# Cross-attention on one core: key tiles in pairs, projections at the end of a pair

### Which function is being tuned?

```
# per batch; heads in 4 groups of 4
q = x @ Wq (+ bq);  k = ctx @ Wk (+ bk);  v = ctx @ Wv (+ bv)
att = einsum('bhqd,bhkd->bhqk', q, k) * D ** -0.5       # 256 queries x 1601 keys, all visible
y   = einsum('bhqk,bhkd->bhqd', softmax(att, axis=-1), v)
out = residual + concat_heads(y) @ Wo (+ bo)
```

### What was edited?

Tiles are taken in pairs (0,1), (2,3), ... (8,9); tiles 10, 11 and 12 keep the order of before. At an even tile q of a pair TensorE now computes the scores of q + 1 and of q + 2, then the maxima of q, then the weighing of q; at q + 1 it computes no scores, weighs, and then computes the maxima of q + 1. ScalarE's exponentials are issued in the same order. The projections move: the query from tile 1 to tile 3, and keys and values from (0, 4) and (0, 4) to (1, 5) and (1, 5) in the first block, from (0, 7) and (3, 5) to (1, 7) and (5, 9) in the second, so that each stands at the second tile of a pair. The number of matmuls and of all other operations is the same.

```diff
     if small:
-        Q_AT, KEYS_AT, VALUES_AT, UNIT_STEPS, VALUE_STEPS = 1, (0, 4), (0, 4), (1,), (2,)
+        Q_AT, KEYS_AT, VALUES_AT, UNIT_STEPS, VALUE_STEPS = 3, (1, 5), (1, 5), (1,), (2,)
     else:
-        Q_AT, KEYS_AT, VALUES_AT, UNIT_STEPS, VALUE_STEPS = 1, (0, 7), (3, 5), (0, 1, 2, 3), (0, 1, 2, 3)
+        Q_AT, KEYS_AT, VALUES_AT, UNIT_STEPS, VALUE_STEPS = 3, (1, 7), (5, 9), (0, 1, 2, 3), (0, 1, 2, 3)
     OUT_AT = 8 if small else 12
+    PAIRS = (0, 2, 4, 6, 8)
 ...
                     for q in range(KT):                          # ScalarE
-                        if q < KT - 1:
+                        if q in PAIRS:
+                            for kt in (q + 1, q + 2):
+                                exp(at.s, k, kt)
+                        elif q < KT - 1 and q - 1 not in PAIRS:
                             exp(at.s, k, q + 1)
-                        elif at.next_step:
+                        elif q == KT - 1 and at.next_step:
                             exp(at.s + 1, k + 1, 0)
 ...
                     for q in range(KT):                          # TensorE
-                        if q < KT - 1:
+                        if q in PAIRS:
+                            for kt in (q + 1, q + 2):
+                                score(at.s, k, *at.unit(0)[0:2], kt)
+                        elif q < KT - 1 and q - 1 not in PAIRS:
                             score(at.s, k, *at.unit(0)[0:2], q + 1)
 ...
-                        maxima(at, q)
+                        if q - 1 not in PAIRS:
+                            maxima(at, q)
 ...
                         weigh(at, k, q)
+                        if q - 1 in PAIRS:
+                            maxima(at, q)
```

### What did one profiled run look like?

The page is one execution under the profiler, slowest core; times in us unless marked ns, Lnnn a source line. Parts: engine busy times, 40 slices in busy tenths (PEclk is TensorE's granted clock), DMA queues, the critical chain, the costliest instruction groups (busy, mean ns, idle before and its releaser), DMA issues. The chain is left out here.

```text
span 6772.9 us, 118841 instructions
## 1 busy us (share of the span) xinstructions
PE 5281.6 (78%) x40849; PEld 3232.4 (48%) x40849; DVE 4062.4 (60%) x8634; ACT 2685.9 (40%) x3382; POOL 1840.7 (27%) x1602
## 2 busy tenths in 40 slices
PE   4777499999999977227777647999999999999541
PEld 3555355555555535114555434555555555555311
DVE  4555577777777753644444445666666666665348
ACT  1222155555555542212222223555555555555220
POOL 1000000000000002212222213565565666666100
PEclk9777699999999987557777777999999999999765
DMA  1111121212212200334444204333333334332000
GB/s 35 28 28 28 42 55 39 63 47 47 63 32 62 60 4 0 78 68 93 93 93 102 57 1 98 99 100 94 98 100 97 96 99 101 95 99 68 7 0 12
DMA packets 330669, 420.03 MB, mean 62 GB/s; under 512 B 95432, under 2 KB 213072, under 8 KB 328144
## 3 DMA queue, kind: packets, MB, share of 16 engines
q1 hardware_dynamic: 328912, 407.29, 25.1%
q10 hardware_dynamic: 1280, 6.56, 0.4%
HBM read 160.55 MB, written 95.70 MB: 38 GB/s over the span
## 5 line engine op out<-in xcount | busy, mean ns | idle before, releaser
L2670 DVE TENSOR_REDUCE c_maxima<-c_psA 128x1 f32<-128x512 f32 (+1 forms) x3328 | 2081.2, 665 | 865.8 <-PE c_psA L2450 850.8
L2318 ACT ACTIVATE YT<-c_psS 128x1024 f32<-128x1024 f32 (+1 forms) x1664 | 1703.3, 1024 | 1181.6 <-PE c_psS L2476 650.5
L2450 PE MATMUL c_psA<-c_KS,c_QS 96*128 96x512 f32 (+1 forms) x4096 | 1197.9, 381 | 120.8 <-DVE c_KP L2647 63.0
L2234 POOL TENSOR_TENSOR c_sums<-c_sums,YT 128x1024 f32<-128x1024 f32 x448 | 1061.8, 2370 | 170.7 <-ACT YT L2318 100.8
L2450 PEld LDWEIGHTS c_psA<-c_KS,c_QS 96*128 96x128 f32 x4096 | 692.1, 193 | 329.4 <-DVE c_KP L2647 103.4
L2493 PE MATMUL c_psO<-YT,XO 128*32 128x256 f32 (+1 forms) x9984 | 796.7, 391 | 3.2 <-ACT YT L2318 3.0
L2480 PE MATMUL c_psS<-c_QS,c_KS 98*128 98x256 f32 (+1 forms) x3328 | 625.5, 310 | 7.6 <-issue 7.6
L2476 PE MATMUL c_psS<-c_QS,c_KS 98*128 98x512 f32 (+1 forms) x1664 | 613.2, 450 | 8.2 <-issue 8.2
L2480 PEld LDWEIGHTS c_psS<-c_QS,c_KS 98*128 98x128 f32 (+1 forms) x3328 | 449.6, 187 | 266.4 <-issue 216.6
L2476 PEld LDWEIGHTS c_psS<-c_QS,c_KS 98*128 98x128 f32 (+1 forms) x1664 | 245.7, 186 | 314.0 <-issue 237.8
L2493 PEld LDWEIGHTS c_psO<-YT,XO 128*32 128x32 f32 (+1 forms) x9984 | 223.3, 108 | 360.6 <-issue 281.0
(11 more groups left out here) (303 smaller groups left out, 6999.2 us busy)
## 6 DMA issues: line engine op xcount, KB each, us to landing
c_KS<-c_KP SPq DMA_DIRECT2D x1536, 64.0 KB, 2.0
c_KS<-c_KP SPq DMA_DIRECT2D x768, 72.1 KB, 2.1
c_KS<-c_k_parts SPq DMA_DIRECT2D x48, 800.5 KB, 10.8
c_k_parts<-c_KP SPq DMA_DIRECT2D x16, 1601.0 KB, 6.2
a_KS<-a_k_parts SPq DMA_DIRECT2D x48, 512.0 KB, 7.3
a_QS<-a_q_parts SPq DMA_DIRECT2D x48, 512.0 KB, 13.6
c_QS<-c_q_parts SPq DMA_DIRECT2D x192, 128.0 KB, 2.6
c_q_parts<-c_QP SPq DMA_DIRECT2D x80, 256.0 KB, 2.0
```

The source lines that it names most:

```text
L2234: nc.gpsimd.tensor_tensor(sums[:, :, :], before, E[:, (k * KT + q) % ER, :, :], ALU.add).then_inc(added, 1)
L2318: nc.scalar.activation(E[0:n, (k * KT + kt) % ER, :, :], psS[0:n, (k * KT + kt) % SR, :, :], ACT.Exp, scale=scale).then_inc(exped, 1)
L2450: ins = mm(psA[:, slot, j * n:j * n + n], QS[0:MAX_AT, slot_q, g if small else 0, hh, qt * P:qt * P + P], KS[0:MAX_AT, slot_k, g if small ...
L2670: nc.vector.tensor_reduce(maxima[:, qt, heads[0]:heads[0] + len(heads), c], src, AX.X, ALU.max).then_inc(free[job[0]], 1)
```

### How long did it take before?

| what | value |
| --- | --- |
| time, median of 3 runs | 6788.2 us (6781.35 to 6813.71) |
| profiled execution: its time, its span | 6774.6 us, 6772.9 us |
| TensorE busy | 5281.6 us, 78% |
| VectorE busy | 4062.4 us, 60% |
| ScalarE busy | 2685.9 us, 40% |
| GpSimd busy | 1840.7 us, 27% |
| reductions of the maxima (VectorE, L2670) | 3328, 665 ns each |
| exponentials (ScalarE, L2318) | 1664, 1024 ns each |
| granted clock, mean | 0.864 of full speed |

### What happened to the run time?

New time over old: 0.9878, so faster.

The changed kernel takes 6708.2 us (median of 4 runs, 6703.0 to 6717.9) against 6786.1 us of the kernel before (4 runs): ratio 0.9878, 95% interval 0.9849 to 0.9908, 78 us or 1.2% less. The profiled execution took 6717.9 us with a span of 6716.2 us, 57 us less than that of before.

What follows compares the result with a forecast made beforehand. Both cross-attentions were taken as bound by TensorE. Merged weighings save 198 us, slot waits give back 160 and scores in a row return 72: net 110 us less, so 6680 us, range 6550 to 6830.

Steps and rivals of the forecast that it cites:

- both large effects: Over the two cross-attentions: merged weighings save 198 us, waits for PSUM slots at projections give back 160 us.
- net gain of 110 us: Whole kernel: 198 - 160 + 72 = 110 us less, so 6680 us predicted.
- bound by TensorE in both blocks: Both cross-attentions: TensorE busy 1824 of 2000 us and 1976 of 2100 us, so its order sets a tile's cost.
- Each separate group of narrow weighings: Every tile: a separate group costs 0.31 us; merging two in five pairs a step, 2 x 64 steps, saves 198 us.
- The maxima right ahead of a projection: End of a pair: key or value halves wait about 0.5 us for a PSUM slot, 256 + 64 times, 160 us.
- Two scores in a row: Behind the 160 key halves: scores before the next maxima return 0.45 us of waiting for the keys' low part, 72 us.
- The way to a slower kernel: Second block's 320 projections: second weighing waits 0.5 us for its exponential, giving about 6910 us; slower by over 0.5%: 0.16.

### Why was the prediction right?

**The main cause of the 78 us is two effects of about 200 us each that nearly cancel.** Merging two weighings in every pair saved some 0.34 us in each of 640 pairs, about 210 us. Putting maxima right ahead of a projection made the projections wait for a slot in PSUM, which cost nearly as much: with the maxima moved ahead of the second weighing at these projections alone, the kernel took 6606 us instead of 6708. Two smaller gains, 54 and 22 us, are nearly all that is left. The prediction had both large effects with their signs and a net gain of 110 us. That the net came out near is in part luck: the loss was larger than forecast by 10 to 50 us, depending on how it is counted, the gain from two scores in a row was some 20 us smaller, and two gains of some 20 us each that the forecast did not have made up for most of that.

**The kernel was said to be bound by TensorE in both blocks, and it is.** No operation was taken out, and VectorE's busy time stayed within 17 us (4062.4 and 4045.9). The order of TensorE's work alone moved the time by 78 us, and other orders of the same work gave from 6606 to 7232 us.

**Each separate group of narrow weighings was said to cost 0.31 us beyond its products, and the change to save 198 us by merging two in each pair. This held.** An undisturbed pair takes 3.04 us instead of 3.38, so 0.34 us less, or 218 us over 640 pairs. It is the weighings that matter: with the two scores still in a row but the weighings apart, a pair took 3.37 us; with the weighings in a row but the scores apart, 3.17. Starting from the order with all weighings apart, merging them only in pairs without a half of keys or values took the kernel from 6709 to 6606 us, 103 us less for some 320 pairs, which is 0.32 us each. The traces show where the time sits: at a change from wide products to narrow ones and back, the weights are loaded only as the matmul starts, while maxima after scores have theirs 0.23 us early. The Trainium skill, "TensorE: Matmul & The Clock Gate", section "The mechanism", says that TensorE pulls a weight load ahead of running matmuls when it goes to other rows or to the background buffer. The trace agrees for maxima behind scores (their 96 rows are not other rows than the scores' 98, so it would be the background buffer), and shows no such load across the change to or from the narrow products. Width need not be the reason. In the kernel before, the weights of scores behind a projection, which has 128 columns as they do but works on 64 rows, are loaded as late, 1.06 us after the start of the projection and with the matmul itself:

```profile
1502.66 0.30 PEld L2476 LDWEIGHTS c_psS<-c_QS,c_KS 98*128 98x128 f32 x2 [0.33 <-issue]
1502.66 0.73 PE L2476 MATMUL c_psS<-c_QS,c_KS 98*128 98x512 f32 x2
```

No run here tells which difference between the two kinds, columns, rows or number format, makes the load late.

**The maxima right ahead of a projection were said to make it wait 0.5 us for a PSUM slot, 160 us in all. The mechanism was right, and the size about right as idle time, too small as lost time.** The changed kernel's trace shows 310 such waits, 170 us of idle time: 0.65 us at 247 of them, where the projection starts 1.37 us after the maxima, and 0.17 us at the 63 where the maxima are the short ones of 66 columns. The estimate let the projection start 1.08 us after the maxima. It had taken the time of the first reduction from maxima that followed scores; behind a weighing the first of the two maxima is itself 0.10 us later, and from the end of the first reduction to the projection another 0.2 us pass. By the difference of runs the loss is larger than the idle time: 102 us between the change as made and the order with the maxima moved ahead at the projections, although that order has 310 pairs without merged weighings, 105 us at 0.34 each, so 207 us. The second block has 250 of the 310 halves and gained only 9 us; freed of the wait it took 2037 us instead of 2115. Maxima right ahead of the projections in the kernel before, without pairs, made 207 us of idle time at the projections, where that kernel had 17.

The Trainium skill, "PSUM — Partial Sum Buffer", section "Specifications (TRN2)", gives 8 banks of 512 fp32 values for each partition. The three slots, the two buffers of scores (1024 values each) and the one of results fill eight such banks; no run here tried a fourth slot.

**Two scores in a row were said to give 72 us back, where the maxima behind a projection waited for the keys' low part (what rounding leaves over, which VectorE adds last). About 54 us were measured**, as the difference between the run with only the projections moved (6763 us) and the one with scores in a row and the weighings apart (6709 us). The moved projections alone gave 22 us more (3 to 35), which the prediction did not have: the values stand at later tiles and wait 0.8 us for reductions in all, instead of 15.1.

**The way to a slower kernel, the second weighing waiting for its exponential by 0.5 us at each of 320 projections, did not come; a small wait did.** It shows in the pair behind a projection of the values or keys, where ScalarE copies the projection first: there two weighings at 5000.55 in the second block took 1.15 us busy instead of 1.07, and the weights of the second were loaded only when the exponential was done. The matmuls themselves stand idle for 2.2 us in all, but the weight loads of the weighings waited for an exponential 208 times (66.5 us) instead of 110 (33.7 us). In the trace some 85 pairs of weighings are 0.04 to 0.3 us longer than the usual 1.00 to what follows, 10 us in all.

Taken apart by runs the 78 us are 22 (projections moved), 54 (scores in a row), 103 (weighings merged where no projection is due) and -102 (the other pairs merged, less the slot wait). These are differences between neighbours in a chain of runs, so their sum of 77 us proves nothing by itself; what supports the terms is that the timelines give the same sizes, 0.34 us for a merged pair and 0.43 us at a projection.

### What carries over to other kernels?

Where TensorE sets the pace, count the changes between kinds of products (here wide and narrow), not only the products: merging two narrow groups was worth 0.34 us each time here. When work is regrouped, look at what lands right ahead of the user of a shared ring of buffers; of three slots, a job that takes two must not stand right behind jobs that have just filled two. Two effects of 200 us each can hide behind a result of 78, and the group's idle time with its releaser (here, projections that wait for a reduction) shows the second one at once.

### What did the runs show of the hardware that was not expected?

With the maxima put right ahead of the projections in the kernel before, and nothing else changed, it became 450 us slower, though the projections waited only 190 us more for reductions. The rest goes with the granted clock, 0.95 and 0.90 over the two blocks (1731 and 2496 us) instead of 0.99, which by an estimate is worth up to 294 us: more stretches at the lower of the two levels, 1.2 GHz, came in among those at 2.4. In the second block they make 516 us, against 62 in the kernel before. The timeline shows how the long ones began: about once a batch a projection waited 1.46 us for a reduction, and behind it everything took about twice as long for some 30 us, the scores 1.22 us where 0.73 is usual. Timeline and windows of that run (the clock is the last number but two):

```profile
5017.15 0.73 PE L2480 MATMUL c_psS<-c_QS,c_KS 98*128 98x256 f32 x4
...
5020.82 2.08 PE L2439 MATMUL c_psA<-c_wv,c_kv 64*128 64x128 f32 x16 [1.46 <-DVE c_maxima L2674]
5022.83 1.22 PE L2480 MATMUL c_psS<-c_QS,c_KS 98*128 98x256 f32 x4
```

```profile
5021.00:5051.00 30.00, 29.10 (x144) 17.58 (x148) 10.65 (x24) 9.72 (x13) 13.43 (x7) 0.50 0.23 57
5052.00:5072.00 20.00, 18.04 (x160) 11.26 (x158) 10.99 (x18) 8.77 (x12) 8.98 (x5) 1.00 0.29 78
```

The second block of that run has 16 waits of 1.3 to 1.8 us, and the clock fell during or within 3 us of 13 of them. The changed kernel has as many waits at projections (310, 170 us of idle time), but none over 0.8 us, and its clock stayed at 0.99 in that block. The two other runs that have some 15 waits of 1.3 to 1.8 us there (the weighings apart, and the scores apart) have 15 and 26 stretches at the lower level, 75 and 127 us; the ones that have none (before, after, only moved, and maxima ahead of the second weighing at projections) have 4 to 12, 31 to 62 us. So the lower clock went with these longer waits and not with the number of short ones; no run changed them alone. It is not the whole account: in the first block of the run that was 450 us slower 159 us were at the lower level without any such wait, and why its stretches in the second lasted 30 us and more, and those of the run with the weighings apart 3 to 10, was not settled.
